# LN1's sums over partitions by 32x32 transposes on VectorE and a DRAM row instead of matmuls with ones

## What was changed

The matrix of ones and its four matmuls go. VectorE transposes s1 and s2 in 32x32 blocks and adds each block's 32 columns, which leaves 128x64 partial sums; four small transfers bring the four groups of 32 partitions side by side, and VectorE adds them and makes mean and variance on 32x32 tiles. ScalarE's square root comes once, behind the gate's third panel, instead of twice behind the second and third. The finished scale and shift are transposed once more, written to DRAM as two rows of 1,024, and read back onto all 128 partitions. The affines of the first twelve column tiles now stand before the Silus of gate panels 6 to 11, two each, where eight stood before panels 4 to 7. All carry tokens are loaded before panel 4; four of the eight came after it.

```diff
@@ sync
+        sy.wait_ge(s_red, 2)
+        for e in range(2):
+            sy.dma_start(gat[:, e * 64:(e + 1) * 64], red[32 * e:32 * e + 32, :]).then_inc(d_gat, 16)
+        sy.wait_ge(s_lnt, 1)
+        sy.dma_start(AP(ln1_row.tensor, 0, [[32, 32], [TOK, 2], [1, 32]]),
+                     AP(lnt, 0, [[64, 32], [32, 2], [1, 32]])).then_inc(d_lnw, 16)
+        sy.wait_ge(d_lnw, 16)
+        for t1, e in ((s2, 1), (s1, 0)):
+            sy.dma_start(t1[:, :], AP(ln1_row.tensor, e * TOK, [[0, 128], [1, TOK]])).then_inc(d_lnb, 16)
@@ gpsimd
-        g.memset(ones[:, :], 1.0).then_inc(s_iota, 1)
         for i in range(4):
             panel(i)
-        for c in range(4):
+        for c in range(NCH):
             carry(c)
         panel(4)
-        for c in range(4, NCH):
-            carry(c)
@@ tensor, in the loop over the gate's panels
-            if dt in (1, 2):
-                f = dt - 1
...
-                t.matmul(P[6][:, :], ones[:, :], s1[:, f * NT:(f + 1) * NT], start=True, stop=True)
-                t.matmul(P[7][:, :], ones[:, :], s2[:, f * NT:(f + 1) * NT],
-                         start=True, stop=True).then_inc(s_lst, 1)
@@ scalar
         silu(0)
+        sc.wait_ge(s_red, 2)
+        for e in range(2, 4):
+            sc.dma_start(gat[:, e * 64:(e + 1) * 64], red[32 * e:32 * e + 32, :]).then_inc(d_gat, 16)
         silu(1)
-        mean_and_std(0)
         silu(2)
-        mean_and_std(1)
-        silu(3)
-        for dt in range(4, KT):
-            for k in ([2 * dt - 8, 2 * dt - 7] if dt < 8 else [dt]):
+        sc.wait_ge(s_var, 1)
+        sc.activation(lnv[:, 32:64], lnv[:, 0:32], AF.Sqrt, bias=epsc[0:32, 0:1]).then_inc(s_std, 1)
+        for dt in range(3, KT):
+            for k in [] if dt < 6 else [2 * dt - 12, 2 * dt - 11] if dt < 12 else [dt]:
                 affine(k)
             silu(dt)
@@ vector
+        v.wait_ge(s_s1, H)
+        v.transpose(atmp[:, 0:TOK], s1[:, :]).then_inc(s_trn, 1)
         v.wait_ge(s_sq, H)
         v.wait_ge(s_s2, H - 2)
         v.tensor_add(s2[:, :], s2[:, :], sq[:, :]).then_inc(s_s2, 1)
-
-        for f in range(2):
...
-            v.reciprocal(s2[:, sl], s2[:, sl]).then_inc(s_rstd, 1)
...
+        v.transpose(atmp[:, TOK:2 * TOK], s2[:, :]).then_inc(s_trn, 1)
+        for e in range(2):
+            v.wait_ge(s_trn, e + 1)
+            v.tensor_reduce(red[:, e * 32:(e + 1) * 32], AP(atmp, e * TOK, [[2 * TOK, 128], [32, 32], [1, 32]]),
+                            AX.X, ALU.add).then_inc(s_red, 1)
+        v.wait_ge(d_gat, 64)
+        v.tensor_reduce(tot[:, :], AP(gat, 0, [[256, 32], [1, 64], [64, 4]]), AX.X, ALU.add).then_inc(s_tot, 1)
...
+        v.reciprocal(lns[:, 32:64], lnv[:, 32:64]).then_inc(s_rstd, 1)
...
+        v.transpose(lnt[:, :], lns[:, :]).then_inc(s_lnt, 1)
+        v.wait_ge(d_lnb, 32)
```

More of the change, by code:

```diff
@@ L97, in build_program @@
     lnb_col = dram("lnb_col", [128, KT])
+    ln1_row = nc.dram_tensor("ln1_row", [2, TOK], F32).ap()
     out_loc = nc.dram_tensor("out_loc", [TOK, D], F32, kind="ExternalOutput").ap()
@@ L138, in build_program @@
     wr = at("wr", [128, 128], F32, nc.sbuf_base - 4 * KB)
+    sbase = nc.sbuf_base - 4 * KB
+    red = at("red", [128, 64], F32, sbase)
+    gat = at("gat", [32, 4 * 64], F32, sbase + 256)
+    tot = at("tot", [32, 64], F32, sbase + 1280)
+    lnm = at("lnm", [32, 64], F32, sbase + 1536)
+    lnv = at("lnv", [32, 64], F32, sbase + 1792)
+    lns = at("lns", [32, 64], F32, sbase + 2048)
+    lnt = at("lnt", [32, 64], F32, sbase + 2304)
     junk = at("junk", [128, 2 * NT], F32, nc.sbuf_base - 4 * KB)
-    ones = small("ones", [128, 128], F32)
     lng = small("lng", [128, KT], F32)
@@ L177, in build_program @@
     d_car, d_wo = sem("d_car"), sem("d_wo")
+    d_gat, d_lnw, d_lnb = sem("d_gat"), sem("d_lnw"), sem("d_lnb")
     d_xr = [sem(f"d_xr{i}") for i in range(NCH)]
@@ L182, in build_program @@
     d_out = sem("d_out")
-    s_st, s_grp, s_z, s_lst, s_wo = sem("s_st"), sem("s_grp"), sem("s_z"), sem("s_lst"), sem("s_wo")
+    s_st, s_grp, s_z, s_wo = sem("s_st"), sem("s_grp"), sem("s_z"), sem("s_wo")
     s_gate, s_up, s_dn = sem("s_gate"), sem("s_up"), sem("s_dn")
@@ L190, in build_program @@
     s_lam, s_ll, s_wexp, s_qev, s_col = sem("s_lam"), sem("s_ll"), sem("s_wexp"), sem("s_qev"), sem("s_col")
-    s_sq, s_mu, s_std, s_aff, s_gsil = sem("s_sq"), sem("s_mu"), sem("s_std"), sem("s_aff"), sem("s_gsil")
+    s_sq, s_std, s_aff, s_gsil = sem("s_sq"), sem("s_std"), sem("s_aff"), sem("s_gsil")
     s_std2, s_xb, s_fsil = sem("s_std2"), sem("s_xb"), sem("s_fsil")
@@ L197, in build_program @@
     s_y, s_s1, s_s2, s_msq, s_var = sem("s_y"), sem("s_s1"), sem("s_s2"), sem("s_msq"), sem("s_var")
+    s_trn, s_red, s_tot, s_mean = sem("s_trn"), sem("s_red"), sem("s_tot"), sem("s_mean")
     s_rstd, s_ln1, s_ar, s_a, s_y2 = sem("s_rstd"), sem("s_ln1"), sem("s_ar"), sem("s_a"), sem("s_y2")
+    s_lnt = sem("s_lnt")
     s_wev, s_bn, s_mv, s_rs2, s_nm2 = sem("s_wev"), sem("s_bn"), sem("s_mv"), sem("s_rs2"), sem("s_nm2")
@@ L488, in _ @@
                 elif idx == 6:
-                    t.wait_ge(s_mu, 2)
-                    t.wait_ge(s_var, 2)
+                    t.wait_ge(s_e, H)
+                elif idx == 7:
+                    t.wait_ge(s_pdve, sum_count(2, 2, 7))
                 for k in range(KT):
@@ L641, in silu @@
                               AF.Silu).then_inc(s_gsil, 1)
[L643 to L648, removed]
         def affine(k):
@@ L800, in _ @@
         v.tensor_add(s2[:, :], s2[:, :], sq[:, :]).then_inc(s_s2, 1)
-        for f in range(2):
[L803 to L809, removed]
-            v.reciprocal(s2[:, sl], s2[:, sl]).then_inc(s_rstd, 1)
[L811 to L814, removed]
+        v.wait_ge(s_s2, H - 1)
+        v.transpose(atmp[:, TOK:2 * TOK], s2[:, :]).then_inc(s_trn, 1)
[5 more added lines that the diff above has]
+        v.tensor_reduce(tot[:, :], AP(gat, 0, [[256, 32], [1, 64], [64, 4]]), AX.X, ALU.add).then_inc(s_tot, 1)
+        v.wait_ge(s_tot, 1)
+        v.tensor_scalar_mul(lnm[:, :], tot[:, :], 1.0 / D).then_inc(s_mean, 1)
+        v.wait_ge(s_mean, 1)
+        v.tensor_mul(tot[:, 0:32], lnm[:, 0:32], lnm[:, 0:32]).then_inc(s_msq, 1)
+        v.wait_ge(s_msq, 1)
+        v.tensor_sub(lnv[:, 0:32], lnm[:, 32:64], tot[:, 0:32]).then_inc(s_var, 1)
+        v.wait_ge(s_std, 1)
+        v.reciprocal(lns[:, 32:64], lnv[:, 32:64]).then_inc(s_rstd, 1)
+        v.wait_ge(s_rstd, 1)
+        v.scalar_tensor_tensor(lns[:, 0:32], lnm[:, 0:32], -1.0, lns[:, 32:64],
+                               ALU.mult, ALU.mult).then_inc(s_ln1, 1)
+        v.wait_ge(s_ln1, 1)
+        v.transpose(lnt[:, :], lns[:, :]).then_inc(s_lnt, 1)
+        v.wait_ge(d_lnb, 32)
         def normalise(k):
```

## The program it belongs to

```python
def _L0_attn_ref(x, Wq, Wv, Wg, Wo, beta, ln_g, ln_b):
    q = (x @ Wq).reshape(B, S, H, Dh)
    v = (x @ Wv).reshape(B, S, H, Dh)
    ...  # states[t] = sigmoid(beta) * states[t-1] + v[t]
    y = (q * states).reshape(B, S, D)
    mu = jnp.mean(y, axis=-1, keepdims=True)
    var = jnp.var(y, axis=-1, keepdims=True)
    y = (y - mu) * jax.lax.rsqrt(var + LN_EPS) * ln_g + ln_b
    gate = jax.nn.silu(x @ Wg)
    y = y * gate
    return y @ Wo
...
x = _layernorm(x + _L0_attn_ref(x, ...), axis=-1)
x = _layernorm(x + _L0_ffn_ref(x, ...), axis=-1)   # SwiGLU, 2048 -> 8192 -> 2048
```

## The kernel as it stood

| | before |
|---|---|
| median of 3 runs | 1797.31 us (1796.42 to 1797.49) |
| the profiled execution: its own time / its span | 1796.27 us / 1794.7 us |
| PE busy | 1781.9 us (99%) |
| DVE busy | 544.0 us (30%) |
| ACT busy | 212.8 us (12%) |
| chain that ended last, by engine | PE 99%; DMA 1% |
| granted TensorE clock, all cores | 0.998 to 0.999 |

### One profiled run, no edit

How to read it: one execution, slowest core, us unless ns; L and a number is a source line. 1 busy time by engine, 2 the same in 40 slices (tenths; PEclk the granted TensorE clock), 3 DMA queues, 4 the chain that set the end, 5 groups by cost and what they waited for, 6 DMA issues and landing times.

```text
span 1794.7 us, 21164 instructions; the slowest of 8 cores (1792.8 to 1794.7 us)
## 1 busy us (share of the span) xinstructions
PE 1781.9 (99%) x8350; PEld 808.5 (45%) x8350; DVE 544.0 (30%) x798; ACT 212.8 (12%) x345; POOL 99.2 (6%) x196
## 2 busy tenths in 40 slices
PE   8999999999999999999999999999999999999998
PEld 3444444444444444444444444444444444444443
DVE  5318868355210122111122111122111122111136
ACT  2011134211200000000000000000000000000025
POOL 3111110000000000000000000000000000000000
PEclk9999999999999999999999999999999999999999
DMA  9998666291167445554445444445554445446304
GB/s 169 168 171 141 110 106 117 83 211 36 24 113 121 71 77 84 81 84 75 71 76 85 74 71 71 70 77 82 83 84 75 71 76 84 75 70 101 65 24 165
DMA packets 49280, 165.76 MB, mean 92 GB/s; under 512 B 20768, under 2 KB 21024, under 8 KB 35872
## 3 DMA queue, kind: packets, MB, share of 16 engines
q0 software_dynamic: 26784, 141.83, 47.6%
q1 hardware_dynamic: 20960, 18.64, 3.7%
q10 hardware_dynamic: 1440, 3.93, 0.6%
HBM read 293.63 MB, written 8.39 MB: 168 GB/s over the span
## 4 chain that ended last, share of the span: by engine, by line
PE 99%; DMA 1%; DVE 0%; ACT 0%; issue 0%; SPq 0%; DVEq 0%; ACTq 0%
PE p L518 25%; PE p L509 25%; PE p L525 22%; PE p L386 14%; PE p L469 6%; PE p L346 5%; PE p L570 3%; DMA x_f<-x_t 1%; PE p L427 0%; PE p L464 0%; PE p L463 0%; ACT acc L713 0%; DVE xT L727 0%; DVE xsq L905 0%; DVE acc L901 0%
## 5 line engine op out<-in xcount | busy, mean ns | idle before, releaser
L518 PE MATMUL p<-act,gu 128*128 128x512 bf16 x2048 | 463.0, 379 | 0.0
L509 PE MATMUL p<-act,gu 128*128 128x512 bf16 x2048 | 463.0, 379 | 0.0
L525 PE MATMUL p<-wd_s,hbuf 128*128 128x512 bf16 x1792 | 396.0, 379 | 0.0
L882 DVE TENSOR_TENSOR hbuf<-sil,p 128x512 bf16<-128x512 f32 x128 | 88.0, 688 | 789.5 <-PE p L518 789.0
L509 PEld LDWEIGHTS p<-act,gu 128*128 128x128 bf16 x2048 | 200.2, 98 | 241.8
L518 PEld LDWEIGHTS p<-act,gu 128*128 128x128 bf16 x2048 | 200.2, 98 | 241.9
L525 PEld LDWEIGHTS p<-wd_s,hbuf 128*128 128x128 bf16 x1792 | 175.2, 98 | 211.6
L386 PE MATMUL p<-xT,ring 128*128 128x512 bf16 x1152 | 252.4, 379 | 0.0
L868 DVE TENSOR_TENSOR acc<-acc,p 128x512 f32<-128x512 f32 x224 | 154.1, 688 | 233.4 <-PE p L525 233.4
L686 ACT ACTIVATE sil<-p 128x512 f32<-128x512 f32 x128 | 76.4, 597 | 1178.3 <-PE p L509 1178.3
L386 PEld LDWEIGHTS p<-xT,ring 128*128 128x128 bf16 x1152 | 112.5, 98 | 132.8 <-issue 1.1
(11 more groups left out here) (93 smaller groups left out, 497.8 us busy)
## 6 DMA issues: line engine op xcount, KB each, us to landing
gu<-wgu POOLq DMA_DIRECT2D x64, 1024.0 KB, 10.2
wd_s<-wd POOLq DMA_DIRECT2D x31, 1024.0 KB, 16.1
ring<-wpan POOLq DMA_DIRECT2D x36, 512.0 KB, 7.2
wo_s<-wo POOLq DMA_DIRECT2D x16, 512.0 KB, 9.3
acc<-x_loc SPq DMA_DIRECT2D x8, 1024.0 KB, 12.2
xcar<-x_car POOLq DMA_DIRECT2D x8, 512.0 KB, 22.7
out_loc<-acc ACTq DMA_DIRECT2D x8, 416.0 KB, 3.7
xT<-x_t POOLq DMA_DIRECT2D x6, 512.0 KB, 30.1
```

What stands on the lines that cost most here:

```text
L509: mm = t.matmul(gb[:, :], gu[:, off + k * 128:off + (k + 1) * 128], AP(act, n2 * 4 * D + k * 128, [[NCH * D, 128], [D, 4], [1, 128]]), sta ...
L518: mm = t.matmul(ub[:, :], gu[:, off + D + k * 128:off + D + (k + 1) * 128], AP(act, n2 * 4 * D + k * 128, [[NCH * D, 128], [D, 4], [1, 128]]),
L525: return t.matmul(P[4 + q % 4][:, :], hbuf[:, hoff:hoff + 128], rhs, start=(kk == 0), stop=(kk == WP - 1))
L882: v.tensor_mul(hbuf[:, off:off + NT], sil[:, (u % 2) * NT:(u % 2 + 1) * NT], P[2 + u % 2][:, :]).then_inc(s_fh, 1)
```

## Measured

New time over old: 0.998, so close to no change.

| | before | after |
|---|---|---|
| median of the undisturbed runs | 1797.20 us (15 runs) | 1793.42 us (9 runs) |
| ratio after / before, 95% interval | | 0.998 (0.9972 to 0.9989) |
| the profiled execution: its own time / its span | 1796.27 / 1794.7 us | 1794.13 / 1792.5 us |
| PE busy | 1781.9 us | 1779.2 us |
| first panel matmul to first output-projection matmul | 255.3 us (one core 256.0) | 251.9 us on all 8 cores |

A forecast was written before the change was run, and what follows sets the result against it. TensorE was taken to bound the kernel, its only two waits, 5.1 us together, lying in the first microseconds. Removing four f32 matmuls gave 1797.31 - 3.43 = 1793.9 us, range 1792.6 to 1796.4, all else hidden.

The forecast's parts named there:

- The main cause: On TensorE, behind the gate's second and third panels: removing four f32 matmuls saves 1.71 + 1.72 = 3.43 us, nothing replacing them.
- A change within 0.2%: Whole kernel: the time stays within 0.2% of before, chance 0.52; faster by over 0.2% had 0.41, slower 0.07.
- Nothing taken off another engine does so by itself.: From start-up to the end, only instructions taken off TensorE shorten the run; removing another engine's work alone saves nothing.
- The late start of the normalisation: VectorE's normalisation, at 269.67 us before, starts at 274 us, at worst 283, after the row reaches DRAM by 264.
- the bound of 9.3 us for a broadcast: Reading the DRAM row back: each of two broadcasts takes at most 9.3 us, like a 512 KB load beside others.
- How late it might be: Normalisation start may slip to about 291 us, as Silu 6 is wanted when panel 8 ends, near 298 us.
- The binding step: Gate banks: Silu 6, behind two affines, is wanted when panel 8 ends, near 298 us.
- The rival path in the prediction: DRAM round trip delays normalisation to near 300 us, TensorE waits 9 us, time 1803 us; slower by over 0.2%: 0.07.
- TensorE waits for neither: Carry tokens and panel 4 only trade places, in a stretch where TensorE waits for neither; no time charged.

## Afterwards

### Why the prediction was right, and where it was off

- **The main cause, 3.43 us forecast.** The kernel became faster because TensorE, which works without a gap from the start-up to the end, no longer runs four f32 matmuls. With only these put back into the changed kernel it took 0.9997 of the time before, and the stretch from the first panel matmul to the output projection went from 251.9 back to 255.3 us on all eight cores; with only these left out of the old kernel it took 0.9984 of it. The term of the sum was 1.71 + 1.72 us, read from the start of the first f32 matmul to the next bf16 one; put back, it measured 1.72 + 1.72. The forecast of 1793.9 us stands beside 1793.42 measured. A change within 0.2% was held the likeliest, with 0.52 against 0.41 for more; the medians lie 0.21% apart and the interval covers both sides, so the times do not decide between the two.
- **"Nothing taken off another engine does so by itself."** Held. The change also takes one of two square roots with its table loads and all full-width passes for mean and deviation away. With the matmuls put back and all that still gone, no gain was left that could be measured.
- **The late start of the normalisation: right in the end, wrong in a part.** The forecast was 274 us, at worst 283; measured 271.9 to 282.7 over the eight cores. The row was put in DRAM by 264 us, and was there at 263.0 to 266.2. The part that failed is the bound of 9.3 us for a broadcast: the two of the slowest core took 12.6 and 16.0 us, issued 0.7 us behind the next panel load of the same core, so the start came at the end of the range. It cost nothing, since VectorE, with 16 rounds of three passes, was waiting for the gate again by 341 us.
- **How late it might be: 291 us forecast.** Confirmed by moving the root two panels later: the cores that started by 286.8 us lost nothing, those that started at 293.0 us or later waited, and the start less the wait gives 290.5 us on the slowest core. The binding step was the one named, the Silu of panel 6: TensorE stood still until its first half had run, near 302.1 us. In the changed kernel the slowest start was thus about 10 us inside, counted from each core's own first panel matmul (282.7 - 95.8 = 186.9 us after it, against 290.5 - 93.8 = 196.7).
- **The price of a start too late: too small.** The rival path in the prediction, a start near 300 us with 9 us of waiting, charged only the wait. With the root two panels later a wait of 4.7 us lengthened the stretch by 6.6, as the granted clock fell to 0.50 behind it; on another core a wait of 2.1 us lengthened it by 3.7 at a clock of 1.00, as five shorter pauses of some 0.3 us followed, one per panel.
- **"TensorE waits for neither" carry tokens nor panel 4: too broad.** It was read from the slowest core alone. Another core of the same profile waited 0.5 us for carry tokens, and in the old order without the f32 matmuls three cores waited 0.4 to 1.8 us; with the new order no core did, in three profiles. Between the 3.8 us of the medians and the 3.4 us of the matmuls some tenths remain, which this may explain; the intervals are too wide to show it.

### What to carry to other kernels

Where one engine works without a gap, price a change by that engine's own instructions, from the start of the removed one to the start of the next, and check the rest only for whether it still arrives in time. A reduction over partitions of a small statistic can leave TensorE for VectorE transposes, a gather and a DRAM row, if TensorE has other work for as long as that takes, here 28 to 39 us from the first transpose to the first normalisation; reckon that slack as the time at which the first buffer runs out, and read waits on all cores, not on the slowest alone.

### What the runs showed of the hardware that was not expected

**Where a wait lowers the clock.** With the four matmuls left out of the kernel before, the waits of 1.7 and 1.8 us for carry tokens left the granted clock at 1.00 on core 3 and core 7. With the root two panels later, waits for a gate panel's PSUM bank did both: behind 2.1 us on core 6 it stayed at 1.00, behind 2.3 us on core 2 and 4.7 us on core 0 it fell to 0.50, for some 3 us (303 to 306 us on core 0). Both values are the two levels of 2.4 and 1.2 GHz. The Trainium skill, "TensorE: Matmul & The Clock Gate", section "Part 1: The HAM clock gate", says that this gate passes either half of the pulses or all of them, 1.2 or 2.4 GHz. The rows agree, 0.90 and 0.88 being windows that hold a change.

**Who is ahead of a broadcast.** The two 512 KB broadcasts from a row of 8 KB were run by all eight cores in four kernels: the changed one, and it with the matmuls put back, with the old order of loads and with the later root. They landed between 3.7 and 16.6 us after their issue. What goes with the time is the next panel load of the same core, issued on another queue. In the changed kernel core 3 issued the broadcasts 0.7 us behind that load and had them after 12.6 and 16.0 us; core 2 issued them 0.3 us ahead of it and had them after 4.6 and 6.7. The timelines of core 3, then core 2:

```profile
265.48 0.53 POOL L287 DMA_DIRECT2D ring<-wpan  x1 [6.38 <-PE p L405]
...
266.22 0.82 SPq L242 DMA_DIRECT2D s<-ln_row  x2
```

```profile
264.68 0.82 SPq L242 DMA_DIRECT2D s<-ln_row  x2
264.97 0.53 POOL L287 DMA_DIRECT2D ring<-wpan  x1 [6.38 <-PE p L405]
```

Over the 32 cores of the four profiles: on the nine that issued the first broadcast 0.4 to 1.5 us behind the load it took 9.5 to 13.0 us, on the 22 that issued it ahead of the load or at most 0.1 us behind it 3.7 to 5.8, and on one that was 0.2 us behind 8.4. No experiment moved the load alone, so this is a pattern and not yet a cause. The neighbour is a rival, as far as two cores can be compared whose times are each counted from their own first instruction: in 15 of the 16 pairs of neighbours (0 and 1, 2 and 3, and so on) the core that issued later also started its normalisation later, by 2.7 to 12.7 us. But in the sixteenth, with the old order of loads, core 2 issued 2.2 us later than core 3, ahead of its own panel load, and started 0.2 us earlier; and with the matmuls put back, where all eight cores issued ahead of their loads, the later core of a pair had its first broadcast after 3.7 to 4.3 us too. The Trainium skill, "HBM Reference", section "Specifications (TRN2)", says that the two cores of a domain share its bandwidth. No run here shows that this sharing is the reason.

**A transpose costs a pass.** VectorE's transpose of 128x1024 f32 took 1.24 us, as long as its add of the same size (1.23 us). The Trainium skill, "VectorE: DVE Perf Modes", section "The three transpose paths", says that it works in 32x32 blocks alone; the trace agrees in what it leaves to be done, four small transfers of 1.8 to 2.4 us that bring the four groups of partitions together.
